# Expert sums kept beside the gathered rows, and added to the output by whole batches near the end

**Profiler page.** One profiled execution on the slowest core, in us unless ns is written; L12 is line 12 of the kernel. 1 busy time (PEld: TensorE's weight loads), 2 busy tenths in 40 slices (PEclk: granted clock), 3 DMA queues, 4 the chain that ended last, 5 costly groups with the idle time before them and its releaser, 6 DMA issues. The chain is left out here.

```text
span 1034.7 us, 17613 instructions
## 1 busy us (share of the span) xinstructions
PE 863.7 (83%) x4670; PEld 703.7 (68%) x4670; DVE 874.0 (84%) x2334; ACT 702.4 (68%) x1595; POOL 761.0 (74%) x748
## 2 busy tenths in 40 slices
PE   5889999999999999999974009999988888888881
PEld 4567777777777777777754008999877777777770
DVE  5699999999999999999988977999877777777771
ACT  4889999899989999999860005666655555555550
POOL 2378888888888888888773017888888888888885
PEclk8999999999999999999986558999999999999996
DMA  9567767877778777775551404555555555555564
GB/s 308 167 179 172 184 143 188 200 181 171 165 164 200 196 164 183 155 165 111 98 133 32 142 20 115 97 98 98 96 96 98 98 98 100 98 96 96 98 94 51
DMA packets 80747, 138.41 MB, mean 134 GB/s; under 512 B 23849, under 2 KB 61250, under 8 KB 80450
## 3 DMA queue, kind: packets, MB, share of 16 engines
q0 software_dynamic: 35840, 73.42, 42.7%
q1 hardware_dynamic: 43234, 62.94, 18.7%
q10 hardware_dynamic: 1632, 1.57, 0.5%
HBM read 69.75 MB, written 91.23 MB: 156 GB/s over the span
## 5 line engine op out<-in xcount | busy, mean ns | idle before, releaser
L1015 POOL DMA_INDIRECT out_x<-retr,row_ids x128 | 204.3, 1596 | 40.8 <-issue 37.5
L363 PE MATMUL kq_banks<-xn_split,w_split 128*128 128x512 f32 x768 | 195.7, 404 | 3.6 <-DVE frac L758 3.6
L1009 POOL DMA_INDIRECT wide<-xn_rows,row_ids x128 | 126.1, 985 | 77.7 <-DVE row_ids L842 38.9
L472 PE MATMUL kq_banks<-xn_split,w_split 128*128 (+1 forms) x768 | 169.0, 356 | 0.2 <-ACT sq_area L619 0.2
L363 PEld LDWEIGHTS kq_banks<-xn_split,w_split 128*128 128x128 f32 x768 | 140.5, 190 | 33.5 <-issue 4.6
L397 PE MATMUL proj_banks<-wo_c,retr 128*128 128x257 f32 x512 | 143.8, 407 | 19.7 <-DVE row_area L698 19.7
L766 DVE TENSOR_TENSOR_SCAN w_nat<-bank,wide 128x1024 f32<-128x1024 bf16 x64 | 146.0, 2282 | 0.4 <-POOL w_nat L955 0.4
L472 PEld LDWEIGHTS kq_banks<-xn_split,w_split 128*128 128x128 f32 x768 | 130.4, 192 | 0.7 <-ACT sq_area L619 0.6
L378 PE MATMUL bank<-xn_split,w_split 128*128 128x512 f32 x384 | 106.2, 412 | 28.9 <-DVE wide L728 28.9
L378 PEld LDWEIGHTS bank<-xn_split,w_split 128*128 128x128 f32 x384 | 67.2, 188 | 73.0 <-DVE wide L728 61.4
L625 ACT ACTIVATE w_split<-kq_banks 128x256 fp32r<-128x256 f32 x128 | 49.2, 384 | 93.8 <-PE kq_banks L495 93.5
(11 more groups left out here) (130 smaller groups left out, 2149.9 us busy)
## 6 DMA issues: line engine op xcount, KB each, us to landing
out_x<-row_area POOLq DMA_DIRECT2D x64, 512.0 KB, 5.8
x_sb<-in_L_attn_x SPq DMA_DIRECT2D x32, 512.0 KB, 3.7
xn_rows<-row_area SPq DMA_DIRECT2D x32, 512.0 KB, 3.4
xn_rows<-rope_rows SPq DMA_DIRECT2D x16, 384.0 KB, 10.7
row_area<-in_L_ffn_Wqkv SPq DMA_DIRECT2D x8, 384.0 KB, 6.1
wide<-xn_rows,row_ids POOLq DMA_INDIRECT x128, 3.0
out_x<-retr,row_ids POOLq DMA_INDIRECT x128, 3.9
logit_rows<-lg_sb SPq DMA_DIRECT2D x64, 16.0 KB
```

Source lines behind the costliest of these rows:

```text
L363: mm = pe.matmul(bank[:, :], w_split[:, n, c, wp, f * P:(f + 1) * P], part[:, j, c, :], start=(g + c == 0), stop=(g + c == 3))
L472: mm = pe.matmul(ps[1][:, 0:QW], xg_split[:, m % 2, xpart, c * P:(c + 1) * P], w_cur[:, row + c, wp, :], start=(g + c == 0), stop=(g + c = ...
L1009: nc.gpsimd.indirect_dma_start(out=xg[:, ahead % 16, :], out_offset=None, in_=xn_rows, in_offset=bass.IndirectOffsetOnAxis(ap=row_ids[:, a ...
L1015: nc.gpsimd.indirect_dma_start(out=out_rows, out_offset=bass.IndirectOffsetOnAxis(ap=row_ids[:, behind:behind + 1].bitcast(U32), axis=0), ...
```

**Timings so far.**

- time, median of 3: 1034.87 us (1034.69 to 1036.31)
- time of the profiled execution: 1036.41 us
- span of its profile: 1034.7 us
- busy PE / DVE / ACT / POOL: 863.7 / 874.0 / 702.4 / 761.0 us
- DMA, software queue: 73.42 MB, 42.7% of 16 engines' span
- DMA, first hardware queue: 62.94 MB, 18.7%

**Task.**

```python
def reference(x, ...):                                  # x: 16 x 1024 x 256, float32
    xn = layernorm(x)
    x = x + attn(xn, ...) + ffn(xn, Wr, Wqkv, Wo)

def attn(x, ...):                                       # attention stage
    key, value, query = x @ Wk.T + bk, x @ Wv.T + bv, x @ Wq.T + bq
    key_phase = tanh(key @ Wkp.T + bkp) * phase_scale
    query_phase = tanh(query @ Wqp.T + bqp) * phase_scale
    mem_real, mem_imag = cumsum of value*cos(key_phase), value*sin(key_phase), in chunks of 64 tokens
    retrieved = (mem_real * cos(query_phase) + mem_imag * sin(query_phase)) / sqrt(256)
    return x + layernorm(retrieved, ln_g, ln_b) @ Wo.T + bo

def ffn(X, Wr, Wqkv, Wo):                               # 8 experts, width 128
    topk_vals, topk_I = top_k(sigmoid(X @ Wr.T) per batch and expert, 128 of 1024 tokens)
    Xg = X[topk_I]                                      # 16 x 8 x 128 x 256
    Q, K, V = split(Xg @ Wqkv[e]); Q, K turned by position (rope on 64 columns)
    AV = softmax(masked Q K^T / sqrt(128)) @ V * topk_vals
    out[topk_I] += AV @ Wo[e]                           # rows of one batch can be chosen by several experts
```

**Patch.** The rows of `xn_rows` grow from 352 to 608 floats: a running sum of 256 floats, the token's 256, the rope table's 96. The attention's result of each half is stored plainly into the sums, by SyncE's queue, where before GpSimd added it to the output. Each expert unit gathers whole rows, VectorE adds the scaled result to the sum in the gathered row, and the whole row is scattered back without accumulation; a gather waits for the scatter of 16 units earlier, which is that of the same batch. When the last but one expert of a batch (units 104 to 111, batches 8 to 15) or its last (units 112 to 119, batches 0 to 7) is scattered, SyncE reads the sums of the whole batch (1024 rows, 1 MB) into one of two buffers and GpSimd issues an accumulating DMA of them to the output. Units 120 to 127 scatter their rows to the output with accumulation, as before. The diff, without the lines that only declare or rename semaphores:

```diff
 K = SEQ // 8
-GROW = D + 3 * RH
+ROPE = 2 * D
+ROW = ROPE + 3 * RH
 QW = 3 * HP + 2
...
 EXPERT_UNITS = NB * E
+SUM_UNIT = EXPERT_UNITS - 3 * NB // 2
+ADD_UNIT = SUM_UNIT + NB
 
...
 
-        xn_rows = nc.dram_tensor("xn_rows", [NTOK, GROW], F32, kind="Internal").ap()
+        xn_rows = nc.dram_tensor("xn_rows", [NTOK, ROW], F32, kind="Internal").ap()
 
...
         frac = sb("frac", [P, 2, 2, HALF])
-        wide = sb("wide", [P, 12 * HALF])
+        wide = sb("wide", [P, 16 * ROW])
         trig = wide[:, 0:8 * HALF].rearrange("p (s c n t) -> p s c n t", s=2, c=2, n=2)
...
         tanh_flat = tanhs[:, :, :, :].rearrange("p s n t -> p (s n t)")
-        xg = wide[:, 0:16 * GROW].rearrange("p (s w) -> p s w", s=16)
-        xp = retr[:, :, :, :].rearrange("p h c t -> p (h c t)").rearrange("p (s w) -> p s w", s=8)
+        xg = wide[:, :].rearrange("p (s w) -> p s w", s=16)
+        sums = [retr[:, :, :, :].rearrange("p h c t -> p (h c t)"), frac[:, :, :, :].rearrange("p s n t -> p (s n t)")]
 
...
                 sp.dma_start(out_blocks[b], x_blocks[b]).then_inc(x_copied[j], 16)
-                sp.dma_start(xn_batches[b][:, D:GROW], rope).then_inc(rope_in, 16)
+                sp.dma_start(xn_batches[b][:, ROPE:ROW], rope).then_inc(rope_in, 16)
 
...
                     sp.wait_ge(xn_done, 4 * h + 4)
-                    sp.dma_start(xn_halves[h][:, :, 0:D], xn_sb[:, slot]).then_inc(xn_out[slot], 16)
+                    sp.dma_start(xn_halves[h][:, :, D:ROPE], xn_sb[:, slot]).then_inc(xn_out[slot], 16)
                 if m % 2 == 0 and has(s, -2, UNITS - 10):
...
                                      lg_sb[part * E:(part + 1) * E, half, :]).then_inc(lg_out[half], 16)
+                if m % 2 == 0 and has(s, 6, UNITS + 6):
+                    h, slot = 4 * k + (m - 6) // 2, (m - 6) // 2 % 2
+                    sp.wait_ge(final_done, 4 * h + 4)
+                    sp.dma_start(xn_halves[h][:, :, 0:D], y_sb[:, slot]).then_inc(y_out[slot], 16)
 
...
                 sp.wait_ge(xn_out[j], 16 * NB // 2)
                 sp.wait_ge(xn_added[j], 16 * NB // 2)
             for j in range(2):
-                sp.wait_ge(y_added[j], 16 * NB)
+                sp.wait_ge(y_out[j], 16 * NB)
                 sp.wait_ge(x_copied[j], 16 * NB // 2)
             sp.wait_ge(tp_mm, UNITS)
             for e in range(E):
                 sp.dma_start(w_qkv[:, e, :, 0:3 * HP], Wqkv[e].rearrange("(h p) j -> p h j", p=P)
                              ).then_inc(ffn_in, 16)
+            for c in range(NB):
+                unit = SUM_UNIT + c
+                wait(sp, sums_added[c % 2], 16 * (c // 2))
+                sp.wait_ge(scattered[unit % 8], 16 * (unit // 8 + 1))
+                sp.dma_start(sums[c % 2].rearrange("p (r d) -> p r d", d=D),
+                             xn_batches[unit % NB].rearrange("(p r) d -> p r d", p=P)[:, :, 0:D]
+                             ).then_inc(sums_in[c % 2], 16)
 
 
         @block.tensor
...
                     for c in range(2):
-                        mm = pe.transpose(ps[0][:, c * P:(c + 1) * P], xg[:, g, c * P:(c + 1) * P], ident[:, :])
+                        mm = pe.transpose(ps[0][:, c * P:(c + 1) * P], xg[:, g, D + c * P:D + (c + 1) * P], ident[:, :])
                     mm.then_inc(xg_mm, 1)
...
                 if has_final:
-                    wait(dve, y_added[(m - 5) // 2 % 2], 16 * (2 * k + (m - 5) // 4))
+                    wait(dve, y_out[(m - 5) // 2 % 2], 16 * (2 * k + (m - 5) // 4))
                     wait(dve, rstd2_done, u - 4)
...
                     row = xg[:, m, :]
-                    cos = row[:, D:D + RH].unsqueeze(1).unsqueeze(1).to_broadcast([P, 2, 2, RH])
+                    cos = row[:, ROPE:ROPE + RH].unsqueeze(1).unsqueeze(1).to_broadcast([P, 2, 2, RH])
                     wait(dve, qkv_done, n + 1)
                     nc.vector.tensor_tensor(turn_a[:, m % 2], rotated, cos, ALU.mult).then_inc(turn_done, 1)
                     for h in range(2):
-                        sin = row[:, D + (1 + h) * RH:D + (2 + h) * RH].unsqueeze(1).to_broadcast([P, 2, RH])
+                        sin = row[:, ROPE + (1 + h) * RH:ROPE + (2 + h) * RH].unsqueeze(1).to_broadcast([P, 2, RH])
                         nc.vector.tensor_tensor(turn_b[:, m % 2, :, h, :], rotated[:, :, 1 - h, :], sin, ALU.mult
...
                 if has_out:
                     wait(dve, denom_done, n - 2)
                     nc.vector.reciprocal(row_scale[:, u % 2:u % 2 + 1], denom[:, :]).then_inc(scale_done, 1)
-                    wait(dve, scattered[(m - 3) % 8], 16 * (2 * k + (m - 3) // 8))
                     wait(dve, xp_mm, n - 2)
                     wait(dve, scale_done, n - 2)
-                    nc.vector.tensor_scalar(xp[:, (m - 3) % 8, :], ps[6 + u % 2][:, 0:D], row_scale[:, u % 2:u % 2 + 1], None,
-                                            ALU.mult).then_inc(xp_done, 1)
+                    row_sums = xg[:, (m - 3) % 16, 0:D]
+                    if i is None or i < ADD_UNIT + 3:
+                        nc.vector.scalar_tensor_tensor(out=row_sums, in0=ps[6 + u % 2][:, 0:D],
+                                                       scalar=row_scale[:, u % 2:u % 2 + 1], in1=row_sums,
+                                                       op0=ALU.mult, op1=ALU.add).then_inc(xp_done, 1)
+                    else:
+                        nc.vector.tensor_scalar(row_sums, ps[6 + u % 2][:, 0:D], row_scale[:, u % 2:u % 2 + 1], None,
+                                                ALU.mult).then_inc(xp_done, 1)
 
             run_expert_rounds(dve, expert_step)
 
...
                     wait(pool, xn_done, 4 * h + 4)
                     settle(pool, pool_passed)
                     nc.gpsimd.dma_start(out_halves[h], xn_sb[:, slot], accum_op=ALU.add).then_inc(xn_added[slot], 16)
-                if m % 2 == 0 and has(s, 6, UNITS + 6):
-                    h, slot = 4 * k + (m - 6) // 2, (m - 6) // 2 % 4
-                    wait(pool, xn_added[slot], 16 * (k + (m - 6) // 8) + 16)
-                    wait(pool, final_done, 4 * h + 4)
-                    settle(pool, pool_passed)
-                    nc.gpsimd.dma_start(out_halves[h], y_sb[:, slot % 2], accum_op=ALU.add
-                                        ).then_inc(y_added[slot % 2], 16)
-
             run_steps(pool, step)
             for j in range(4):
                 pool.wait_ge(xn_out[j], 16 * NB // 2)
+                pool.wait_ge(xn_added[j], 16 * NB // 2)
             for j in range(2):
-                pool.wait_ge(y_added[j], 16 * NB)
+                pool.wait_ge(y_out[j], 16 * NB)
             pool.wait_ge(rope_in, 16 * NB)
-            pool.wait_ge(retr_done, UNITS)
             pool.wait_ge(ids_done, 1)
 
             for n in range(-10, EXPERT_UNITS + 3):
-                ahead, behind = n + 10, n - 3
+                ahead, behind, c = n + 10, n - 3, n - 8 - SUM_UNIT
                 if ahead < EXPERT_UNITS:
-                    wait(pool, rope_done, ahead - 15)
+                    if ahead >= 16:
+                        pool.wait_ge(scattered[ahead % 8], 16 * (ahead // 8 - 1))
                     nc.gpsimd.indirect_dma_start(
                         out=xg[:, ahead % 16, :], out_offset=None, in_=xn_rows,
                         in_offset=bass.IndirectOffsetOnAxis(ap=row_ids[:, ahead:ahead + 1].bitcast(U32), axis=0)
                     ).then_inc(gathered[ahead % 16], 16)
+                if 0 <= c < NB:
+                    pool.wait_ge(sums_in[c % 2], 16 * (c // 2 + 1))
+                    nc.gpsimd.dma_start(out_blocks[(SUM_UNIT + c) % NB], sums[c % 2], accum_op=ALU.add
+                                        ).then_inc(sums_added[c % 2], 16)
                 if behind >= 0:
                     pool.wait_ge(xp_done, behind + 1)
-                    nc.gpsimd.indirect_dma_start(
-                        out=out_rows, out_offset=bass.IndirectOffsetOnAxis(
-                            ap=row_ids[:, behind:behind + 1].bitcast(U32), axis=0),
-                        in_=xp[:, behind % 8, :], in_offset=None, compute_op=ALU.add).then_inc(scattered[behind % 8], 16)
+                    row = bass.IndirectOffsetOnAxis(ap=row_ids[:, behind:behind + 1].bitcast(U32), axis=0)
+                    if behind < ADD_UNIT:
+                        nc.gpsimd.indirect_dma_start(
+                            out=xn_rows, out_offset=row, in_=xg[:, behind % 16, :], in_offset=None
+                        ).then_inc(scattered[behind % 8], 16)
+                    else:
+                        b = behind - ADD_UNIT
+                        pool.wait_ge(sums_added[b % 2], 16 * (b // 2 + 1))
+                        nc.gpsimd.indirect_dma_start(
+                            out=out_rows, out_offset=row, in_=xg[:, behind % 16, 0:D], in_offset=None,
+                            compute_op=ALU.add).then_inc(scattered[behind % 8], 16)
             for g in range(8):
```

(7 more changed lines are left out.)

**Predicted.** GpSimd was taken to bound the expert units, after the change the matrix engine, then DMA engines for the sums: -56 + 102 (137 + 8 less 43) = +46 us, a little off for overlap: 1075 us, range 1043 to 1100.

**After the run.** Change in run time: +5.1%.

| | before | after |
|---|---|---|
| time, median | 1035.13 us (1034.69 to 1036.31) | 1088.11 us (1087.43 to 1088.53) |
| ratio | | 1.0509, 95% interval 1.0491 to 1.0528 |
| span of the profile | 1034.7 us | 1086.5 us |
| busy PE / DVE / ACT / POOL | 863.7 / 874.0 / 702.4 / 761.0 us | 858.4 / 873.3 / 702.2 / 681.6 us |
| DMA, software queue | 73.42 MB | 111.82 MB |

A forecast was written before the change was run, and what follows sets the result against it.

The forecast's parts named there:

- GpSimd sets the pace at 3.18 us a unit, PE can go at 2.64.: Expert stage: GpSimd bound each unit at about 3.18 us; a plain scatter lets the matrix engine bind, taken as 2.68 us.
- The longer rows fit beside the units.: Expert units: rows of 2432 bytes each way, 0.62 MB a unit, take about 2 us of the sixteen DMA engines.
- The attention stage gives nothing.: Attention stage: each half's accumulating store becomes plain, but DVE and PE bind there, so no gain was counted.
- A batch of sums takes 9.8 us of all sixteen DMA engines, 6.5 for the accumulation and 3.3 for the read.: Near the end: each 1.05 MB batch read back and added costs 6.5 + 3.3 = 9.8 us of all sixteen engines.
- gained up to this gather: Expert units before the first batch of sums is added: 112 units at 0.5 us each save 56 us.
- from it to the second accumulation's issue: Start of adding the sums: the first two batches, read ahead into two buffers, were charged 0 us.
- fourteen more batches: Near the end: the fourteen batches after the first two follow at the DMA engines' pace, 137 us.
- from the last accumulation's issue to the end: End of the changed kernel: landing the last batch takes 8 us.
- kernel before, from this gather to the end: End of the kernel before: five full turns, then scatters alone at 1.9 us, about 43 us.
- two batches are read ahead at no cost: Start of adding the sums: two buffers let the first two batches be read ahead, no more; charged 0 us.
- overlap with idle capacity: Whole forecast: some overlap takes a little off the +46 us sum, giving 1075 us.
- The rival, a pace set by the latency of two buffers.: Sums: a pair takes one store's and read's latency, 13 us; 1030 us; faster by over 0.2% had chance 0.11.

**Why the prediction was right.**

The time was forecast as 1075 us, 1043 to 1100, slower by over 0.2% with a chance of 0.86; it is 1088.11 us against 1035.13, 5.1% slower.

**Main cause.** Adding the sums of sixteen batches near the end costs 105 us, twice what the faster loop of units gives. Without the reads and accumulations of the sums the changed kernel took 983.06 us; with them 1088.11. In their stretch the DMA engines' share is 1.00 to 1.05, and the matrix engine has nothing to do from 1000 us on.

**GpSimd sets the pace at 3.18 us a unit, PE can go at 2.64.** Right. With the plain scatter GpSimd's instruction fell from 1596 to 1027 ns and PE ran through the units at 2.65 us without idle time. With the accumulating scatter put back in place of the plain one, sums left out, the time returned to 1038.11 us and the pace to 3.17 us a unit, so the gain is the scatter's time on GpSimd and not the changed buffers or waits. In the whole the loop gives 52.6 us (1035.64 to 983.06).

**The longer rows fit beside the units.** Right: the unit loop moves 233 to 237 GB/s at a DMA share of 0.73 to 0.74, and PE is busy 99.95 of 100 us.

**The attention stage gives nothing.** Right: from 200 to 300 us PE is busy 93.96 us, before 93.98 us, though GpSimd's busy time fell by 5 us per 100.

**A batch of sums takes 9.8 us of all sixteen DMA engines, 6.5 for the accumulation and 3.3 for the read.** Right in the total, but partly by luck. A batch took 9.2 us. The read's 3.3 us held: without the reads the kernel took 1035.75 us, 52.4 less, 3.3 a batch. The accumulation's 6.5 us did not. It was read off the attention stage of the kernel before, as 98.7 engine-us per MB (the time of all packets of the queue, summed over the engines, per megabyte). Without the reads, the queue that carries the accumulations and the scattered rows took 69 engine-us per MB at a share of 1.03; with the rows at the 50 per MB of a plain transfer, the accumulation is left with about 75, or 4.9 us a batch, an estimate. On the other side the forecast left out the scatter of rows beside each batch, 0.31 MB and by the same price about 1 us. Together 3.3 + 4.9 + 1.0 = 9.2 us. Why an accumulated megabyte was dearer in the attention stage, no run shows.

**What was mis-sized.** The sum was made from the point where the first batch is added. GpSimd's gather of that turn, in the kernel before and in the changed one, then the changed kernel's second read of sums, from its issue, and the accumulation that waited for it:

```profile
982.66 0.98 POOL L1009 DMA_INDIRECT wide<-xn_rows,row_ids  x1 [0.30 <-issue]
```

```profile
923.68 0.97 POOL L1022 DMA_INDIRECT wide<-xn_rows,row_ids  x1 [0.35 <-DMA xn_rows<-wide,row_ids]
...
918.34 18.26 DMA frac<-xn_rows
...
936.89 0.97 POOL L1028 DMA_DIRECT2D out_x<-frac  x1 [8.05 <-DMA frac<-xn_rows]
```

| us | forecast | measured |
|---|---|---|
| gained up to this gather | 56 | 59.0 |
| from it to the second accumulation's issue | 0 | 13.2 |
| fourteen more batches | 137 | 130.9 |
| from the last accumulation's issue to the end | 8 | 18.7 |
| kernel before, from this gather to the end | 43 | 52.0 |
| in sum, changed less before | +46 | +51.8 |

The step that was most off is that two batches are read ahead at no cost. The second read took 18.3 us to land, beside the rows of the units and the first accumulation, at a DMA share of 0.95 from 923.7 to 936.9 us. Both ends were put 9 to 11 us too short, the changed kernel's and the kernel before's, and that nearly cancels in the difference: luck again. The 105 us that the sums cost by the run without them are less than the 110.8 us of this table (162.8 - 52.0), because without the sums the last units go at PE's pace: from the same gather to the end that run needs 57.7 us, the kernel before 52.0.

The forecast then took a few us off, from a sum of 1081 us to 1075, for overlap with idle capacity. There was next to none in that stretch (a share of 1.03 from 936.9 to 1067.8 us); without this step the point would have been 7 us from the result instead of 13.

**The rival, a pace set by the latency of two buffers.** It was named as the way to 1030 us, with 13 us for a pair of batches; a pair took 18.4 us. If latency set that pace, four buffers would halve it, some 60 to 70 us less. With four buffers in place of two the kernel took 1077.72 us, 10.4 us less: each read then landed after 20 to 24 us instead of 6.6 to 9.5. One half of the rival was right, that the packets' times of the attention stage overstate what an accumulation uses (75 to 98.7 engine-us per MB); it was not enough to turn the result. The Trainium skill says this of the queues (Trainium Kernel Development and Optimization, Key Constraints): DMAs issued from different engines all run on the same 16 DMA engines and interleave, so issuing them from several saves only issue time. The trace with four buffers agrees, at a share of 1.03 to 1.05 with reads on SyncE's queue and accumulations on GpSimd's.

**Why accumulation is dear.** With the same bytes stored plainly the time was 1052.84 us, 35 us less, and the engines moved 362 GB/s instead of 258 to 265 at the same full share. The software queue over four batches each, accumulated (981.2 to 1017.5 us) and stored plainly (974 to 1000.3 us), packets, MB, share of 16 engines:

```profile
q0 software_dynamic: 893, 5.42, 68.6%
```

```profile
q0 software_dynamic: 896, 5.44, 54.2%
```

That is 73.5 engine-us per MB against 41.9, with the same scatters of rows in both. The Trainium skill (Collectives: The Full Stack, in the section on the bandwidth ceiling and the fold count) says of the DMA engines' add that it is slow not for the arithmetic but because it needs two source reads where a copy needs one. That is told there of transfers between cores; the ratio here, 1.8 in these two lines, is near it. No run here shows the two reads themselves, nor whether the engines or the device memory behind them set the packets' times.

**What to carry to other kernels.**

When one engine's instruction time for a scatter sets the pace, a cheaper form of it is worth what the next engine allows: here 0.5 us a unit. But a change that defers an accumulation must be charged for the whole deferred traffic at the DMA engines' price per megabyte, and for where this traffic may lie. Before, the DMA time of every row's addition lay under the units. After, 16.8 MB are read and 16.8 MB accumulated (sixteen batches of 1.05 MB), the first read from 915 us on, at a share near 1, and from 1000 us on no matmul is left beside them. The price can be estimated in advance from a stretch of the trace where the same kind of DMA runs, as share times engines times time over megabytes. Expect it to differ between stretches (98.7 in the attention stage, about 75 where it mattered), and charge every batch, also the first ones. Where the share is already near 1, more buffers help little: 10 us of 105 here.

**What the runs showed of the hardware that was not expected.**

The time GpSimd spends on an indirect DMA did not follow the length of the row: a gather of rows of 1408 bytes took 985 ns and of 2432 bytes 1001 ns. It followed the kind: an accumulating scatter of 1024 bytes a row took 1596 ns, a plain one of 2432 bytes 1027 ns. For direct DMAs of 1 MB the same shows: a median of 0.93 to 0.96 us with accumulation, 0.57 to 0.58 us without.

On the DMA engines a short accumulating row is dear too. With the accumulating scatter put back behind the long gathers, the sums left out, the share was 0.72 at 138 GB/s; with the plain scatter of the whole row it was 0.73 at 234 GB/s, at a pace of 2.65 us a unit instead of 3.17. Adding 131 KB in rows of 1 KB thus took 0.72 x 16 x 3.17 = 36.5 engine-us less the gather's (half of 0.73 x 16 x 2.65 = 31, if gather and plain scatter of the same rows cost the same), about 21 engine-us or 160 per MB, an estimate from these two runs. The kernel before gives about the same: 0.58 x 16 x 3.17 = 29 engine-us a unit, less 9 for its gather of 0.18 MB at 50 per MB.
